# Two woven stages of a graph network, written out instead of looped

## The edit

`blend` no longer opens a loop: every group is written out with its chunk numbers and semaphore counts as constants. Only `edge_layer1` and `edge_layer2` call `blend`. The other loops (`pipeline`, `weave`) stay.

```diff
-    even, last = -(-most // span), min((nodes - 1) // span, (CH - 1) // NS)
-    for k in range(even):
-        group(k)
-    begun = st.base + st.n
-    group(even)
-    per = st.base + st.n - begun
-    with st.eng.Fori(even + 1, last) as k:
-        st.base, st.n = begun + (k - even) * per, 0
-        group(k)
-    st.base, st.n = begun + (last - even) * per, 0
-    for k in range(last, (max(nodes - 1, (CH - 1) * every) + most) // span + 1):
+    for k in range((max(nodes - 1, (CH - 1) * every) + most) // span + 1):
         group(k)
```

## The computation

```python
def _L1_gnn_ref(node, edge, edge_index, ...):
    xn = node @ Wn
    f = ssp(edge @ We1 + be1)
    f = f @ We2 + be2
    msg = xn[edge_index[1]] * f
    agg = jax.ops.segment_sum(msg, edge_index[0], num_segments=N)
    ...
def _L2_gnn_ref(x, W, b, edge_index):
    x_i = x[dst]
    x_j = x[src]
    feat = jnp.concatenate([x_i, x_j - x_i], axis=-1)
    msg = feat @ W.T + b
    out = jax.ops.segment_max(msg, dst, num_segments=x.shape[0])
    return jnp.where(jnp.isfinite(out), out, 0.0)
...
x = _layernorm(x + _L0_gnn_ref(...), axis=-1)
x = _layernorm(x + _L1_gnn_ref(...), axis=-1)
x = _layernorm(x + _L2_gnn_ref(...), axis=-1)
x = _layernorm(x + _L3_gnn_ref(...), axis=-1)
```

## Baseline

| what | value |
| --- | --- |
| time, median of 3 runs | 5015.67 us (5013.23 to 5020.77) |
| profiled execution: its own time, its span | 5022.95 us, 5021.2 us |
| instructions in the span | 68671 |
| PE, DVE, ACT, POOL busy | 74%, 61%, 51%, 32% of the span |
| granted TensorE clock, mean | 0.84 of full speed |
| stretch of `edge_layer1`, begin to end of its node front and scatters | about 960 to 1530 us |
| stretch of `edge_layer2` | about 1770 to 2230 us |
| DVE busy in 1101 to 1190 us, in 1950 to 2120 us | 60.85 of 89 us, 137.08 of 170 us |

### One profiled run, no edit

How to read it: one execution, slowest core, us unless ns; L and a number is a source line. 1 busy time by engine, 2 the same in 40 slices (tenths; PEclk the granted TensorE clock), 3 DMA queues, 4 the chain that set the end, 5 groups by cost and what they waited for, 6 DMA issues and landing times. The chain is left out here.

```text
span 5021.2 us, 68671 instructions
## 1 busy us (share of the span) xinstructions
PE 3723.1 (74%) x13248; PEld 2135.0 (43%) x13248; DVE 3081.5 (61%) x10103; ACT 2585.3 (51%) x4786; POOL 1611.1 (32%) x1614
## 2 busy tenths in 40 slices
PE   6777356476664467766869998989998979997762
PEld 1222134355552355554435553434444434444652
DVE  6998556466665678873434446864555864336874
ACT  0133134466666756665534444645554644666873
POOL 0377466455540043426350002410001420002437
PEclk8798677788886688888989999999999989996555
DMA  0334234444434434438765556856566855446863
GB/s 26 98 107 106 38 99 109 103 124 125 122 100 126 121 111 122 122 100 233 201 203 180 182 183 225 267 180 208 201 204 221 268 178 176 154 152 205 273 217 114
DMA packets 711511, 788.84 MB, mean 157 GB/s; under 512 B 180390, under 2 KB 415110, under 8 KB 711220
## 3 DMA queue, kind: packets, MB, share of 16 engines
q1 hardware_dynamic: 654518, 684.04, 45.1%
q0 software_dynamic: 49600, 89.68, 6.4%
q10 hardware_dynamic: 7200, 13.11, 0.7%
HBM read 475.95 MB, written 313.99 MB: 157 GB/s over the span
## 5 line engine op out<-in xcount | busy, mean ns | idle before, releaser
L860 POOL DMA_INDIRECT gs_hs<-scratch_hr,gs_ix x200 | 208.1, 1041 | 1265.9 <-DMA gs_ix<-scratch_index 1220.2
L2498 DVE COPY pbn_z<-pbn_p 128x512 f32<-128x512 f32 (+1 forms) x294 | 202.7, 690 | 629.2 <-PE pbn_p L2467 629.0
L2467 PE MATMUL pbn_p<-pbn_y,l_w 128*128 128x512 f32 x1176 | 550.7, 591 | 0.0
L2418 ACT ACTIVATE pbn_y<-pbn_p,norm 128x512 f32<-128x512 f32 (+1 forms) x588 | 423.4, 769 | 181.9 <-PE pbn_p L2458 181.8
L1710 PE MATMUL f_po<-wts,f_hid 128*128 128x128 f32 (+1 forms) x784 | 206.0, 355 | 283.6 <-DVE f_vv L1810 283.6
L2105 PE MATMUL gs_p<-gs_h,l_w1e 128*128 128x512 f32 (+1 forms) x784 | 364.2, 608 | 56.1 <-ACT gs_h L2117 30.9
L2458 PE MATMUL pbn_p<-pbn_h,l_w1e 128*128 128x512 f32 (+1 forms) x784 | 371.6, 597 | 20.0 <-ACT pbn_h L2403 20.0
L2467 PEld LDWEIGHTS pbn_p<-pbn_y,l_w 128*128 128x128 f32 x1176 | 223.3, 190 | 278.6 <-issue 270.7
L2604 POOL TENSOR_TENSOR rn_x<-rn_x,bias_rows 128x512 f32<-128x512 f32 x98 | 124.4, 1269 | 644.7 <-DMA rn_x<-scratch_x 644.6
L2147 DVE BATCH_NORM_STATS2 node_stats<-gs_p 128x512 f32 (+1 forms) x392 | 247.3, 682 | 108.5 <-PE gs_p L2105 108.2
L1710 PEld LDWEIGHTS f_po<-wts,f_hid 128*128 128x128 f32 (+1 forms) x784 | 160.5, 254 | 317.7 <-issue 266.5
(11 more groups left out here) (439 smaller groups left out, 9305.7 us busy)
## 6 DMA issues: line engine op xcount, KB each, us to landing
scratch_zb<-pbn_z SPq DMA_DIRECT2D x194, 256.0 KB
scratch_hr<-pbn_r SPq DMA_DIRECT2D x194, 256.0 KB, 2.4
scratch_x<-e_xo SPq DMA_DIRECT2D x100, 256.0 KB, 3.0
f_x<-in_x SPq DMA_DIRECT2D x97, 256.0 KB
scratch_x<-f_x SPq DMA_DIRECT2D x97, 256.0 KB
pbn_x<-scratch_x SPq DMA_DIRECT2D x97, 256.0 KB
gs_zn<-scratch_zb SPq DMA_DIRECT2D x97, 256.0 KB, 5.3
pbn_z<-scratch_zb SPq DMA_DIRECT2D x97, 256.0 KB
```

Source lines behind the costliest of these rows:

```text
L860: pool.indirect_dma_start(out=out[:, g, :], out_offset=None, in_=table, in_offset=bass.IndirectOffsetOnAxis(ap=ix[:, g * NIX + k:g * NIX + ...
L2418: act.activation(y[:, s, k, 0:n], p1[s % 2][k][:, 0:n], ACT.Relu, scale=norm1[:, 0, k:k + 1], bias=norm1[:, 1, k:k + 1]).then_inc(own_a, o ...
L2467: last = pe.matmul(p2[s % 2][:, 0:n], env.w2[:, i, k, :], y[:, s, k, 0:n], start=k == 0, stop=k == 1)
L2498: v.tensor_copy(z2[:, s, 0:n], p2[s % 2][:, 0:n]).then_inc(written, 1)
```

## Forecast, written ahead of the run

The prediction took VectorE to set the pace in both stages. Removing its jumps was to give 19 us in the first and 5.4 to 14.4 us in the second, taken as 28 us: 4988 us, range 4975 to 5003 us.

## On the chip

Faster: a run takes 0.62% less time than it did.

The kernel took 4986.99 us (median of 4 runs, 4980.06 to 4989.84), against 5017.08 us before: a ratio of 0.9938, 95% interval 0.9921 to 0.9955, or 30 us less. The profiled execution took 4988.24 us with a span of 4986.5 us. Its instructions fell from 68671 to 67410, as register and branch instructions went.

What follows compares the result with a forecast made beforehand.

Steps and rivals of the forecast that it cites:

- VectorE sets the pace of both stages: Both woven stages: TensorE's projection buffer and, in the first, GpSimd's scatter wait for VectorE, so its halts delay the stage.
- A jump costs 6.4 us in the first stage: First stage: four edge chunks with one jump took 87.9 us, straight ones 81.5 us; three jumps cost 19 us.
- The second stage gives between 5.4 us: Second stage: gain from 5.4 us of halts up to 14.4 us, twelve looped chunks at 237.9 against 223.5 us.
- In all 28 us: Whole kernel: both stages' gains together 24 to 33 us, taken as 28 us, giving 4988 us.
- No such halts in the added code: Written-out VectorE code: no halts expected, as straight code ahead of and behind the loops shows none.
- The way to no gain: Both stages: straight code pays for bringing in instructions too; time stays at 5016 us or little above; within 0.2%: 0.10.

## Afterwards

### Why the prediction was right

The first stage is the edge work of the second layer (`edge_layer1`), the second that of the third layer (`edge_layer2`); a halt is a stretch in which VectorE stands idle and the profile names nothing that it waits for.

The main cause is shown: VectorE's jumps back at the end of each loop pass, behind each of which it halted, for 5.7 us (first stage, three times) or 2.7 us (second stage, twice). With VectorE alone written out the kernel took 4987.88 us; with VectorE alone looped and the other four engines written out 5022.32 us; before it was 5017.08 us and after 4986.99 us. The halts make up 22.5 us. The two stages gave 31.5 us in the profiled executions; of the other 9 us a part is the slower run of looped chunks, whose reason was not isolated.

*VectorE sets the pace of both stages, though it is not busy all the time.* Right. The single projection buffer ties TensorE to VectorE: TensorE's waits for VectorE in the first stage fell from 162.9 to 141.3 us, by 21.6 us, and the stage by 20.9 us. Writing out the four other engines alone was worth nothing that shows: 5022.32 us against 5020.39 us for the kernel before in the same series. At their jumps back these engines went on within 0.3 us.

*A jump costs 6.4 us in the first stage, read from scatter to scatter, so three cost 19 us.* Right, and a little low: 20.9 us. With one jump in place of three the first stage lost 7.2 us against written-out code. Reading the price from chunk to chunk was better than adding up halts (17.4 us), since the chunk of a jump grew by 6.1 us, a little more than its halt of 5.7 us, and most of the loop's other chunks were slower too, 20.5 to 20.7 us where written-out code mostly took 20.3 us. The price came out low because the four chunks taken as straight code, 81.5 us, were not all so: VectorE's loop had begun at 1117.0 us, before they ended at 1122.31 us, and the last of them took 20.9 us where the three others took 20.1 to 20.3 us.

*The second stage gives between 5.4 us, its halts, and 14.4 us, the whole slowness of its looped chunks.* Right: 10.6 us. The upper end was too high, as the forecast allowed: the twelve chunks, put at 223.5 us of straight code, took 228.1 us when written out, against 237.9 us looped. That the gain came out near the middle of the range was luck, as no reason was given for the middle. Some 5 us of it lie outside the halts, spread over chunks that hold no jump. Counts worked out in registers are a likely reason; that was argued, not isolated.

*In all 28 us, 4988 us.* The medians fell by 30.1 us. The two stages gave 31.5 us in the profiled executions: 1.9 us more than the sum had for the three jumps (20.9 for 19 us) and some 1.6 us more than it left for the second stage (10.6 for 9 us).

*No such halts in the added code.* Right: the reciprocals that begin a group follow the work before them at once. Two idle times of 1.3 us are put down to "issue" after the change, but that copy is idle for as long in other chunks, where TensorE's transposes are named.

*The way to no gain: the halts are the price of bringing in code, and straight code pays it elsewhere.* Its first half was so, its second was not. The halts are waits for code: in the first halt of 5.7 us two packets of an instruction queue, a DMA queue that moves code, came one after the other, 3 us apart, and between them VectorE ran one instruction; in the two halts of 2.7 us the packets came together or there was only one. Shifting the loop by 64 instructions cut the first stage's halts from 17.4 to 8.4 us with jump and body as they were, and left one packet in each. But straight code does not pay at that price. In 267 us of the first stage the kernel after moved 23 instruction packets, the one before 22 in 289 us, so code still streams in, and no halt shows. The Trainium skill, Runtime: NRT & Kernel Launch, section Instruction fetch mechanics, says the same: instructions are fetched ahead in sequence only, and a taken branch to a target that is not held forces a fetch before work goes on. The trace agrees, with 2.7 and 5.7 us.

VectorE's code came by the queue that the profile calls q14, in packets of 8.2 KB: with VectorE alone written out this queue moved 130 packets in place of 142, and the other instruction queue, q8, 51 as before. A shift by 128 instructions left the halts as they were, while shifts by 64 and by 32 cut those of the first stage; that fits 128 instructions to a packet, though a period of 128 was seen at one shift only. The same section of the Trainium skill gives the fetched block as 16 KiB, 256 instructions. Here one packet of 8.2 KB was enough for VectorE to go on, so on VectorE, by these measurements, the piece is half of that.

What stays open: with the halts cut from 17.4 to 8.4 us the first stage fell by 3.4 us only, as some chunks ran at a lower granted clock; whether the shorter halts brought that about was not tried. So is why VectorE alone halted: its loop bodies were long, 381 instructions by the trace's records in the first stage and 443 in the second, but the length was not varied by itself.

### What to carry to other kernels

Look for an engine whose first instruction of a loop pass is idle for "issue" alone: here that was the larger part of the price of the jump back. Write the loop out on the engine that sets the pace, if it halts at its jumps; on the others here it was only code size. Price it by the distance between equal steps with and without a jump among them, not by the halts alone, and see that the steps taken as straight code really are. Moving the code is a poor cure: 64 instructions ahead of the loop halved the halts of the first stage, but the time was 5013.65 us against 5017.67 us, within the spread of the runs.

### What the runs showed of the hardware that was not expected

- A jump back of VectorE, in bodies of 381 and 443 instructions, cost a halt of 2.7 us where one packet of code (8.2 KB) came within it or two came together, and 5.7 us where two came one after the other, 3 us apart.
- A jump back need not halt. In the same kernel VectorE's loop from 1630 to 1720 us, with a body of 145 instructions, went on 0.3 us after each jump (1630.9 to 1631.2 us), with no packet of an instruction queue in the 2 us around it.
- Which of the two halts it is depends on where the code lies. With 64 or 32 instructions put ahead, the first stage's halts fell from 5.7 us to between 2.7 and 2.9 us; with 128 they stayed; with 32 those of the second stage grew from 2.7 to 3.6 us.
- An idle time named "issue" can be an ordinary wait: the same 1.35 us before the same copy is put down to TensorE in one chunk and to "issue" in another.
